# Loading the high parts of q and k beside the offsets' rows from DRAM, and spreading the maximum's tiles over the steps of an attention kernel

## The chip, the cores and the metric

The kernel runs on one core of one Trainium2 chip. The metric is the time of one execution on the device in microseconds (us). The kernel before takes 4030.13 us (median of 3 runs, 4029.91 to 4030.5). One launch does all the work; no other core takes part.

## What is computed

The reference is a pre-activation attention block with relative positions, in fp32, on `x` of 8 images, 32 x 32 tokens, 768 channels (12 heads of 64):

```python
xn  = group_norm(x)                                  # 32 groups
qkv = xn @ qkv_w.T + qkv_b                           # q, k, v: [B, 12, 1024, 64]
rel_h_attn = einsum('bnhwc,hkc->bnhwk', q5, rel_h)   # offsets along rows of the image
rel_w_attn = einsum('bnhwc,wkc->bnhwk', q5, rel_w)   # offsets along columns
bias   = rel_h_attn[..., :, None] + rel_w_attn[..., None, :]
scores = einsum('bnqd,bnkd->bnqk', q, k) * 64**-0.5 + bias
out    = softmax(scores) @ v
return x + out @ proj_w.T + proj_b
```

## The kernel before

**Three phases.** `project_qkv` computes q, k and v of all images and stores q and k in DRAM twice: as a high part (`q_hi_d`, `k_hi_d`) and as what the high part leaves out (`q_lo_d`, `k_lo_d`). `attend`, the phase that the change touches, works on 48 pairs of heads (8 images x 6 pairs; `n` is the pair). `project_out` multiplies by `proj_w` and adds `x`.

**A pair.** A pair has eight steps, one for each block of 128 keys (`kb` 0 to 7), and two heads (`e` 0 and 1). In a step TensorE does, in this order: four "local" matmuls of 17 rows that put the offsets along rows and the negated maximum into `ps_s` (L1015); for each head two products with `k_crossed` and `q_pair` (L1033, `j` = 0) and two with `k_biased` and `q_biased` (`j` = 1); then `values`, eight half-width matmuls with the exponentials of the step before (L1047). `q_biased` and `k_biased` hold on partitions 0 to 63 the high part of q and k, and above them the rows of the offsets along columns. ScalarE takes the exponential of each head's scores (`exp`, L779), GpSimd adds the exponentials up (L682, L685).

**The next pair's maximum.** Between the products, at places 0 to 4 of a step, stand pieces of work for later pairs: 32 "maximum tiles" for pair n + 1 (`max_tile`, L995, one matmul into `aux`, whose two banks alternate) and four offset products for pair n + 2 (`offsets`, L976 and L977). `TILE_AT` lists for each step the (place, bank) of its tiles. VectorE reduces every tile (`row_max`, L862); a tile must wait until the tile before it in the same bank is reduced. When all 32 are reduced, TensorE transposes the maxima (`transpose_max`, L1001, at the start of step 7), VectorE negates them (L873), and the SyncE queue spreads them into `q_local` (`load_max_rows`, L575).

**Copies on ScalarE.** Once a pair, ScalarE copies the high part of k from `k_max` into `k_biased` (`copy_k`, L717, in step 0) and that of q from `q_pair` into `q_biased` (`copy_q`, L723, in step 5). It also copies the offsets out of `aux` (`copy_offs`, L702 and L704), and splits the offsets along columns into a high part (`w_high`, L731, after the second `exp` of step 6); VectorE makes the low part (`w_low`, L833) and the low part of the other offsets (`h_low`, L825).

**The queue of SyncE (SP)** issues nearly all transfers, in the order of the program. In a pair it waits for the scores of the pair before (`s_done`), then issues: `load_pair` (L515, L516), `load_crossed` (L519, L520), `load_local` (L568), `load_w_high` (L524), `load_v` (L527), `load_max_operands` (L548, L549), `store_o` (L579), the first half of the offsets (`store_h`, L532 and L534), and then a chain in which each transfer needs the one before it: `shift_h` of head 0 (L545, waits for that store), `store_h` of head 1 and `store_w` (L537), `load_w` (L560, waits for `store_w`), `shift_h` of head 1, `load_h_high` (L554, waits for the shifts), and at the end `load_max_rows` (L575). What `load_w` brings is what `w_high` waits for on ScalarE. The queue of ScalarE carries a few small transfers of the denominators, and in step 6 `spread_reciprocals`, two broadcasts of 256 KB into `rec` (L757).

**The last pair** has no next pair. In it VectorE splits `proj_w` into high and low parts for `project_out` (`split_wp`, L852 copies, L854 subtracts), adds half of the exponentials (L844), and inverts the denominators of the pair before (`invert_denominators`, L879), for which ScalarE waits in step 5.

Of the kernel before, what the change touches and what calls it, by code (L numbers as in the profile page):

```python
# [374 lines left out]
def attend(nc, qk_hi, qk_lo, v_pairs, rel_tables, one_hots, local_hots, identity, h_scratch, h_shifted, w_scratch, den_scratch,  # L375
# [15 lines left out]
    with ExitStack() as ctx:  # L391
# [56 lines left out]
        k_copied, q_copied = sem("k_copied"), sem("q_copied")  # L448
# [18 lines left out]
        TILE_AT = (((0, 0), (1, 1), (2, 0), (3, 1), (4, 0), (4, 1)),  # L467
# [43 lines left out]
        def _(sp):  # L511
# [94 lines left out]
            load_crossed(0, 0)  # L606
            load_w_high(0, 0)
# [6 lines left out]
            sp.wait_ge(w_lo_done, 2)  # L614
            load_w(1, 1)
            sp.wait_ge(tile_done, 2)
            sp.wait_ge(k_copied, 1)
# [4 lines left out]
            def pair(n, i):  # L622
# [19 lines left out]
                if more:  # L642
# [3 lines left out]
                    sp.wait_ge(w_lo_done, 2 * (n + 2))  # L646
# [43 lines left out]
        def _(act):  # L690
# [22 lines left out]
            def copy_k(n, s):  # L713
                act.wait_ge(max_in, MAX_IN * (n + 1))
                if positive(SCORES * (n - 1)):
                    act.wait_ge(s_done, SCORES * (n - 1))
                nc.scalar.activation(k_biased[s][own[0], :, :], words(k_max[s][own[0], :, :]), ACT.Identity).then_inc(k_copied, 1)  # L717

            def copy_q(n, s, u):
                act.wait_ge(pair_in, 32 * (n + 1))  # L720
                if positive(SCORES * (n - 1)):
                    act.wait_ge(s_done, SCORES * (n - 1))
                nc.scalar.activation(q_biased[s][own[0], :, :], words(q_pair[u][own[0], :, :]), ACT.Identity).then_inc(q_copied, 1)  # L723

            def w_high(n, s):
# [4 lines left out]
                for e in range(2):  # L730
                    nc.scalar.activation(by_row(q_max[s][w_rows, e, :]), w_raw[:, e], ACT.Identity).then_inc(w_hi_done, 1)  # L731

# [33 lines left out]
            copy_k(0, 0)  # L766
            copy_q(0, 0, 0)
# [13 lines left out]
            def pair(n, i):  # L781
                s = i % 2
                more = before(n, NIT - 2)
                for kb in range(KB):
# [3 lines left out]
                    if kb == 1 and more:  # L788
                        copy_offs(n + 2, 0)
# [5 lines left out]
                    if kb == 0 and before(n, NIT - 1):  # L795
                        copy_k(n + 1, 1 - s)
# [5 lines left out]
                    if kb in (2, 3) and more:  # L802
                        copy_offs(n + 2, kb)
                    if kb == 2 and positive(n):
                        load_denominators(n - 1)
                    if kb == 5 and before(n, NIT - 1):
                        copy_q(n + 1, 1 - s, (i + 1) % 3)
# [6 lines left out]
        def _(dve):  # L814
# [13 lines left out]
            def w_low(n, s, e):  # L828

                dve.wait_ge(w_hi_done, 2 * n + e + 1)  # L830
                if positive(SCORES * (n - 1)):
                    dve.wait_ge(s_done, SCORES * (n - 1))
                nc.vector.tensor_tensor(by_row(q_biased[s][w_rows, e, :]), w_raw[:, e],  # L833
                                        words(by_row(q_max[s][w_rows, e, :])), ALU.subtract).then_inc(w_lo_done, 1)
# [12 lines left out]
            def split_wp(k):  # L847
                if k == 0:
                    dve.wait_ge(k_copied, NIT)
                    dve.wait_ge(w_in, 32 * NIT)  # L850
                dve.wait_ge(wp_in[k % 4], 16 * (k // 4 + 1))
                nc.vector.tensor_copy(wp_hi[:, k, :], wp_slots[k % 4]).then_inc(wp_hi_done, 1)  # L852
# [43 lines left out]
            for e in range(2):  # L896
                w_low(0, 0, e)
# [9 lines left out]
            def pair(n, i):  # L907
# [8 lines left out]
                for kb in range(KB):  # L916
                    first, end = FIRST_TILE[kb], FIRST_TILE[kb + 1]
                    if kb == 1:
# [3 lines left out]
                        tiles(first + 2, end)  # L922
                    elif kb == 2:
# [3 lines left out]
                        tiles(first + 1, end)  # L927
                        if before(n, NIT - 1):
                            w_low(n + 1, 1 - i % 2, 0)
                        if more:  # L930
                            h_low(n + 2, 2)
                    else:
                        tiles(first, end)
                        if kb == 3 and before(n, NIT - 1):
                            w_low(n + 1, 1 - i % 2, 1)
                        if kb == 3 and more:
                            h_low(n + 2, 3)
# [4 lines left out]
                    if kb == 4 and positive(n):  # L942
                        invert_denominators(n - 1)
# [15 lines left out]
        def _(pe):  # L959
# [19 lines left out]
            def max_tile(n, s, t, place, kb):  # L979
# [11 lines left out]
                if t == FIRST_TILE[4] + 1 and before(n, NIT - 1):  # L991
# [26 lines left out]
            def scores(n, i, e, kb, j):  # L1018
# [3 lines left out]
                if kb == 0 and e == 0:  # L1022
                    if j == 0:
                        pe.wait_ge(crossed_in, 32 * (n + 1))
                    else:
                        pe.wait_ge(k_copied, n + 1)
                        pe.wait_ge(q_copied, n + 1)
# [300 lines left out]
```

## Time and profile before

| | |
|---|---|
| median of 3 runs | 4030.13 us |
| the profiled execution, its own time | 4032.18 us |
| its span in the profile | 4030.4 us |
| TensorE (PE) busy | 3857.6 us, 96% |
| VectorE (DVE), ScalarE (ACT), GpSimd (POOL) busy | 49%, 46%, 43% |
| granted TensorE clock, mean | 0.987 of full speed |
| `project_qkv` | to about 1224 us |
| `attend` | about 1224 to 3621 us |
| `project_out` | from 3621 us |

The profiled execution lasts 1.8 us longer than its span, and is 2.05 us above the median. TensorE is busy nearly all the time in all three phases, so what counts is how long its work takes where engines hold one another up. Times in the rows are microseconds from the span's start. A "wait" names the engine and line that ended it.

### The profile page before, as it was taken

The page shows a single profiled execution, that of the slowest core. Times are in us where ns is not written, and L with a number is a line of the kernel's source. Part 1 is how long each engine was busy: PE and PEld are TensorE (multiplying, and loading weights), DVE is VectorE, ACT ScalarE, POOL GpSimd, SP SyncE. Part 2 cuts the span into 40 slices and gives each one's busy share as a digit, 9 for nine tenths or more (in the row PEclk, how much of TensorE's full clock was granted, in tenths as well). Part 3 has the DMA queues.
Part 4 walks back from the last instruction along what each step waited for, and adds up shares of the span by engine and source line. Part 5 has one row for each costly group of instructions (what it writes and reads, how often), then busy time and mean ns, then how long its engine had stood idle before and what let it go on. Part 6 is the DMA issues. An engine that isn't in the chain of part 4 may idle for free. (4 is left out here: it accounts for less than half of the span.)

```text
span 4030.4 us, 48079 instructions
## 1 busy us (share of the span) xinstructions
PE 3857.6 (96%) x17552; PEld 2550.2 (63%) x17552; DVE 1978.3 (49%) x2614; ACT 1841.3 (46%) x1902; POOL 1728.7 (43%) x675
## 2 busy tenths in 40 slices
PE   6999999999995999999999999999999999979999
PEld 5889889889883545554555455555555555537887
DVE  5222222222213666666666666666666666663332
ACT  3211211212114666666666666666666666631111
POOL 1000000000000777777777777777777777750000
PEclk9999999999996999999999999999999999989999
DMA  5333333333337777777777777777777777725554
GB/s 204 111 133 135 127 121 130 138 114 125 114 110 163 152 175 175 166 174 167 171 166 169 173 171 169 175 174 169 174 166 169 168 168 173 167 78 198 188 190 159
DMA packets 522534, 631.46 MB, mean 157 GB/s; under 512 B 291772, under 2 KB 344380, under 8 KB 516600
## 3 DMA queue, kind: packets, MB, share of 16 engines
q1 hardware_dynamic: 500928, 603.39, 57.6%
q10 hardware_dynamic: 21432, 25.81, 2.6%
q8 instruction: 102, 1.67, 0.2%
q14 instruction: 72, 0.59, 0.1%
HBM read 362.48 MB, written 277.59 MB: 159 GB/s over the span
## 5 line engine op out<-in xcount | busy, mean ns | idle before, releaser
L685 POOL TENSOR_TENSOR prob_sum<-prob_sum,prob 128x1024 f32<-128x1024 f32 x570 | 1492.9, 2649 | 159.1 <-ACT prob L779 158.8
L862 DVE TENSOR_REDUCE half_max<-aux 128x1 f32<-128x512 f32 x1504 | 1018.9, 689 | 644.4 <-PE aux L995 637.9
L779 ACT ACTIVATE prob<-ps_s 128x1024 f32<-128x1024 f32 x768 | 776.4, 1025 | 741.2 <-PE ps_s L1033 640.5
L1047 PE MATMUL ps_o<-prob,v 128*64 128x512 f32 x3072 | 743.7, 605 | 0.0
L995 PE MATMUL aux<-shared 128*128 128x512 f32 x1504 | 657.0, 437 | 56.9 <-DVE offs_low L825 23.9
L666 POOL MEMSET offs<- 128x128 f32 x1 | 0.2, 205 | 1198.0 <-POOLq L67 1198.0
L1033 PE MATMUL ps_s<-q_pair,k_crossed 128*128 128x512 f32 x1536 | 487.2, 398 | 0.0
L1033 PE MATMUL ps_s<-q_biased,k_biased 128*128 128x512 f32 x1536 | 480.6, 394 | 0.0
L995 PEld LDWEIGHTS aux<-shared 128*128 128x128 f32 x1504 | 281.6, 187 | 306.2 <-DVE half_max L862 146.9
L347 PE MATMUL ps_qkv<-x_hi,w_hi 128*128 128x512 f32 x1152 | 449.8, 390 | 9.7 <-issue 9.2
L347 PE MATMUL ps_qkv<-x_lo,w_hi 128*128 128x512 f32 x1152 | 449.1, 390 | 0.0
L347 PE MATMUL ps_qkv<-x_hi,w_lo 128*128 128x512 f32 x1152 | 449.0, 390 | 0.0
L682 POOL TENSOR_TENSOR prob_sum<-prob 128x1024 f32<-128x1024 f32 x95 | 226.4, 2403 | 502.4 <-PE aux L1066 424.5
L1047 PEld LDWEIGHTS ps_o<-prob,v 128*64 128x64 f32 x3072 | 186.4, 136 | 335.8 <-issue 326.6
L206 ACT ACTIVATE out_slots<-ps_qkv,bias 128x512 fp32r<-128x512 f32 x192 | 132.1, 688 | 570.0 <-PE ps_qkv L347 570.0
L305 DVE SCALAR_TENSOR_TENSOR out_slots<-ps_qkv,bias,out_slots 128x512 fp32r<-128x512 f32 x192 | 143.0, 748 | 494.0 <-ACT out_slots L206 493.8
L1258 PE MATMUL ps_y<-o_hi,shared 128*128 128x512 f32 x1152 | 356.2, 390 | 23.9 <-DVE o_lo L1220 23.9
L1033 PEld LDWEIGHTS ps_s<-q_biased,k_biased 128*128 128x128 f32 x1536 | 289.8, 189 | 60.4
L1033 PEld LDWEIGHTS ps_s<-q_pair,k_crossed 128*128 128x128 f32 x1536 | 288.5, 191 | 49.3 <-issue 2.4
L1015 PEld LDWEIGHTS ps_s<-q_local,k_local 17*128 17x128 f32 x1536 | 74.9, 182 | 325.7 <-issue 281.7
L1258 PEld LDWEIGHTS ps_y<-o_hi,shared 128*128 128x128 f32 x1152 | 217.1, 188 | 70.0 <-DVE o_lo L1220 24.8
L357 PE MATMUL ps_qkv<-w_hi,x_hi 128*128 128x384 f32 x768 | 257.4, 335 | 1.2 <-DVE w_lo L242 1.2
(85 smaller groups left out, 4291.3 us busy)
## 6 DMA issues: line engine op xcount, KB each, us to landing
q_hi_d<-out_slots SPq DMA_DIRECT2D x96, 256.0 KB, 2.1
q_lo_d<-out_slots SPq DMA_DIRECT2D x96, 256.0 KB, 2.3
k_hi_d<-out_slots SPq DMA_DIRECT2D x96, 256.0 KB, 2.1
k_lo_d<-out_slots SPq DMA_DIRECT2D x96, 256.0 KB, 2.3
v_d<-out_slots SPq DMA_DIRECT2D x128, 192.0 KB, 2.1
q_pair<-q_hi_d SPq DMA_DIRECT2D x48, 512.0 KB, 4.9
q_pair<-q_lo_d SPq DMA_DIRECT2D x48, 512.0 KB, 6.5
shared<-q_hi_d SPq DMA_DIRECT2D x48, 512.0 KB, 14.7
```

Source lines behind the costliest of these rows:

```text
L206: nc.scalar.activation(out_hi[:, s, :].bitcast(F32R), ps[:, g % BANKS, :], ACT.Identity, bias=bias[:, g:g + 1]).then_inc(hi_out, 1)
L305: nc.vector.scalar_tensor_tensor(out_lo[:, s, :].bitcast(F32R), ps[:, g % BANKS, :], bias[:, g:g + 1], out_hi[:, s, :], ALU.add, ALU.subtr ...
L347: last_mm = nc.tensor.matmul(out, w[:, k, cols], x[:, h, k, :], start=(k == 0 and j == 0), stop=(k == CB - 1 and j == 2))
L357: last_mm = nc.tensor.matmul(out, x[:, h, k, toks], w[:, k, cols], start=(k == 0 and j == 0), stop=(k == CB - 1 and j == 2))
L682: nc.gpsimd.tensor_tensor(prob_sum[:, e, :], prob[:, e, 0, :], prob[:, e, 1, :], ALU.add).then_inc(sums[e], 1)
L685: nc.gpsimd.tensor_tensor(prob_sum[:, e, :], prob_sum[:, e, :], prob[:, e, kb % SLOTS, :], ALU.add).then_inc(sums[e], 1)
L779: nc.scalar.activation(prob[:, e, kb % SLOTS, :], ps_s[:, e, :], ACT.Exp).then_inc(exp_done, 1)
L862: nc.vector.reduce_max(half_max[:, t:t + 1], aux[:, BANK[t] * HALF:(BANK[t] + 1) * HALF], AX_X).then_inc(max_done, 1)
L995: mm = nc.tensor.matmul(aux[:, bank], q_max[s][:, e, qb * P:(qb + 1) * P], k_max[s][:, e, half * HALF:(half + 1) * HALF], start=True, stop ...
L1033: mm = nc.tensor.matmul(ps_s[:, e, cols], k[:, e, keys], q[:, e, cols], start=False, stop=(j == 1))
L1047: mm = nc.tensor.matmul(ps_o[own[e], cols], v[s][:, kb, own[e]], prob[:, e, kb % SLOTS, cols], start=(kb == 0), stop=(kb == KB - 1))
L1258: mm = nc.tensor.matmul(ps[:, g, :], w[:, k, cols], o[:, h, k, :], start=(k == 0 and j == 0), stop=(k == CB - 1 and j == 2))
```

## The change

In `attend`, and nowhere else:

- `copy_k` and `copy_q` go. In their place SP issues two transfers more for each pair, `load_biased`, 512 KB each, right after `load_crossed`; TensorE waits for them (`biased_in`) where it waited for the copies. SP no longer waits for `k_copied` before `load_max_operands`.
- `TILE_AT` is laid out anew. There is a place 5, behind `values` and ahead of the local matmuls of the next step. No step has two tiles at place 4 any more.
- `transpose_max` moves from the start of step 7 (behind its local matmuls) to the end of step 6 (ahead of them).
- `w_low` is cut into halves: four pieces in steps 0, 1, 1 and 2, for two in steps 2 and 3. `h_low` and `invert_denominators` move a little within their steps.
- `copy_offs` of the fourth offset product moves from behind the second `exp` of step 3 to ahead of it.
- In the last pair ScalarE makes the high parts of `proj_w` (`copy_wp`), and VectorE only subtracts.

```diff
-        TILE_AT = (((0, 0), (1, 1), (2, 0), (3, 1), (4, 0), (4, 1)),
+        TILE_AT = (((0, 0), (1, 1), (2, 0), (3, 1), (4, 0), (5, 1)),
                    ((0, 0), (1, 1), (3, 1)),
-                   ((1, 1), (3, 1)),
-                   ((0, 1), (2, 1), (4, 1)),
-                   ((0, 1), (1, 0), (2, 1), (3, 0), (4, 1), (4, 0)),
-                   ((0, 1), (1, 0), (2, 1), (3, 0), (4, 1), (4, 0)),
-                   ((0, 1), (1, 0), (2, 1), (3, 0), (4, 1), (4, 0)),
+                   ((1, 1), (3, 1), (5, 1)),
+                   ((1, 1), (3, 1), (5, 1)),
+                   ((0, 0), (1, 1), (2, 0), (3, 1), (4, 0), (5, 1)),
+                   ((0, 0), (1, 1), (2, 0), (3, 1), (4, 0), (5, 1)),
+                   ((0, 0), (1, 1), (2, 0), (3, 1), (4, 0)),
...
+            def load_biased(n, s):
+                sp.dma_start(words(k_biased[s][own[0], :, :]), both(k_hi_d, n)).then_inc(biased_in, 16)
+                sp.dma_start(words(q_biased[s][own[0], :, :]), both(q_hi_d, n)).then_inc(biased_in, 16)
...
                     load_crossed(n + 1, 1 - s)
+                    load_biased(n + 1, 1 - s)
...
                     sp.wait_ge(tile_done, TILES * (n + 1) + 1)
-                    sp.wait_ge(k_copied, n + 2)
...
-            def copy_k(n, s):
-            def copy_q(n, s, u):
...
+            def copy_wp(k):
...
+                nc.scalar.activation(wp_hi[:, k, :], wp_slots[k % 4], ACT.Identity).then_inc(wp_hi_done, 1)
...
-                    if kb == 1 and more:
-                        copy_offs(n + 2, 0)
+                    if kb in (1, 3) and more:
+                        copy_offs(n + 2, 0 if kb == 1 else 3)
...
+                    elif kb == 4:
+                        tiles(first, first + 5)
+                        if positive(n):
+                            invert_denominators(n - 1)
+                        tiles(first + 5, end)
...
-                    if kb == 4 and positive(n):
-                        invert_denominators(n - 1)
...
-                if kb == KB - 1 and before(n, NIT - 1):
-                    transpose_max(n + 1)
                 fill(0)
...
+                fill(5)
                 if kb == 1 and positive(n):
                     denominators(n - 1)
+                if kb == KB - 2 and before(n, NIT - 1):
+                    transpose_max(n + 1)
                 if kb < KB - 1:
                     local_scores(n, s, kb + 1)
```

How instructions now stand, at two places. First the queue of SP in a pair, from the second load of `k_crossed` on; before:

```order
L520 DMA k_crossed<-k_hi_d 64x2x1024
L568 DMA q_local<-h_shifted_d 16x4x512 x4
L524 DMA q_biased<-shared 32x2048
L527 DMA v<-v_d 128x1024
L548 DMA shared<-q_hi_d 64x2x1024
L549 DMA shared<-k_hi_d 64x2x1024
```

and with the change:

```order
L520 DMA k_crossed<-k_hi_d 64x2x1024
L523 DMA k_biased<-k_hi_d 64x2x1024
L524 DMA q_biased<-q_hi_d 64x2x1024
L572 DMA q_local<-h_shifted_d 16x4x512 x4
L528 DMA q_biased<-shared 32x2048
L531 DMA v<-v_d 128x1024
L552 DMA shared<-q_hi_d 64x2x1024
L553 DMA shared<-k_hi_d 64x2x1024
```

Two loads stand ahead of everything that follows in the pair. Second, TensorE from the last products of step 6 to the first of step 7; before:

```order
L1033 MATMUL ps_s<-q_biased,k_biased 128x512 x2
L995 MATMUL aux<-shared 128x512 x2
L1047 MATMUL ps_o<-prob,v 64x512 x4
L1015 MATMUL ps_s<-q_local,k_local 128x512 x4
L1001 MATMUL aux<-ident,mx 128x128
```

and with the change:

```order
L1037 MATMUL ps_s<-q_biased,k_biased 128x512 x2
L1000 MATMUL aux<-shared 128x512
L1051 MATMUL ps_o<-prob,v 64x512 x4
L1006 MATMUL aux<-ident,mx 128x128
L1020 MATMUL ps_s<-q_local,k_local 128x512 x4
```

One tile stands ahead of the values where there were two, and the transpose stands ahead of the local matmuls. In steps 0, 2, 3, 4 and 5 a tile stands where the transpose stands here.

## Rows read from the trace of the kernel before

**Rows 1.** The pair's transpose (L1001); duration min/median/max in ns, first and last start

```profile
L1001 PE MATMUL aux<-ident,mx x48: 327/328/447, 1292.4 to 3559.1; 128*128 128x128 f32 x48
```

**Rows 2.** TensorE in order of time, one pair; start, length, instructions, idle before

```profile
2001.53 0.98 PE L995 MATMUL aux<-shared 128*128 128x512 f32 x2
2002.43 1.94 PE L1047 MATMUL ps_o<-prob,v 128*64 128x512 f32 x8
...
2030.04 0.40 PE L995 MATMUL aux<-shared 128*128 128x512 f32 x1
2030.27 0.62 PE L1033 MATMUL ps_s<-q_biased,k_biased 128*128 128x512 f32 x2
2030.82 1.94 PE L1047 MATMUL ps_o<-prob,v 128*64 128x512 f32 x8
...
2041.77 0.50 PE L995 MATMUL aux<-shared 128*128 128x512 f32 x1 [0.36 <-DVE half_max L862]
...
2047.54 0.47 PE L995 MATMUL aux<-shared 128*128 128x512 f32 x1 [0.47 <-DVE offs_low L825]
```

**Rows 3.** SP queue's own waits, 1450 to 3500 us: us, times, longest

```profile
SPq L545 <- DMA h_d<-offs_low: 408.0, 43, 10.6
...
SPq L575 <- DVE mx_t L873: 229.3, 42, 6.9
```

**Rows 4.** Stretch with the long transfers of a pair: busy us per engine, clock, DMA share

```profile
2022.00:2046.00 24.00, 23.54 (x110) 12.02 (x108) 15.54 (x19) 17.50 (x19) 14.91 (x7) 1.00 1.03 228
```

**Rows 5.** Transfers issued from 1450 to 3500 us: KB each, median us to landing

```profile
rec<-rec_d ACTq DMA_DIRECT2D x84, 256.0 KB, 4.1
...
q_pair<-q_lo_d SPq DMA_DIRECT2D x42, 512.0 KB, 6.5
k_crossed<-k_lo_d SPq DMA_DIRECT2D x42, 512.0 KB, 8.3
k_crossed<-k_hi_d SPq DMA_DIRECT2D x42, 512.0 KB, 10.3
...
shared<-h_shifted_d SPq DMA_DIRECT2D x42, 256.0 KB, 3.1
```

**Rows 6.** Issues of the SP queue in order of time, the same pair

```profile
2055.93 0.33 SPq L560 DMA_DIRECT2D offs_low<-w_d  x1
2056.30 1.28 SPq L545 DMA_DIRECT2D h_shifted_d<-h_d  x2
```

**Rows 7.** ScalarE in order of time, the same pair

```profile
2042.42 1.03 ACT L779 ACTIVATE prob<-ps_s 128x1024 f32<-128x1024 f32 x1 [2.18 <-DMA den_d<-den]
...
2060.77 1.11 ACTq L757 DMA_DIRECT2D rec<-rec_d  x2
...
2063.14 4.02 ACT L731 ACTIVATE shared<-offs_low 32x1024 fp32r<-32x1024 f32 x2
2067.19 1.94 ACT L779 ACTIVATE prob<-ps_s 128x1024 f32<-128x1024 f32 x2
```

**Rows 8.** Transfers issued from 3503 to 3509 us, the last of their kinds

```profile
rec<-rec_d ACTq DMA_DIRECT2D x2, 256.0 KB, 5.1
...
shared<-h_shifted_d SPq DMA_DIRECT2D x1, 256.0 KB, 5.2
```

**Rows 9.** ScalarE in order of time, ahead of the first pair

```profile
1261.71 1.91 ACT L717 ACTIVATE k_biased<-shared 64x2048 fp32r<-64x2048 f32 x1
...
1265.44 0.59 ACT L702 ACTIVATE offs<-aux 64x512 fp32r<-64x512 f32 x1
```

**Rows 10.** TensorE in the last pair, the local matmuls of steps 4 to 7

```profile
3581.42 0.51 PE L1015 MATMUL ps_s<-q_local,k_local 17*128 17x512 f32 x4
...
3585.76 0.51 PE L1015 MATMUL ps_s<-q_local,k_local 17*128 17x512 f32 x4
...
3594.56 0.80 PE L1015 MATMUL ps_s<-q_local,k_local 17*128 17x512 f32 x4 [4.36 <-ACT prob L779]
...
3600.99 0.50 PE L1015 MATMUL ps_s<-q_local,k_local 17*128 17x512 f32 x4
```

More of the change, by code:

```diff
@@ L447, in attend @@
         w_hi_done, w_lo_done = sem("w_hi_done2"), sem("w_lo_done")
[L448 removed]
+        biased_in = sem("biased_in")
         tile_done, max_done, max_ready, max_t_ps, max_t_done = (
@@ L606, in _ @@
             load_crossed(0, 0)
+            load_biased(0, 0)
             load_w_high(0, 0)
@@ L645, in pair @@
                     store_h(n + 2, s, 1)
-                    sp.wait_ge(w_lo_done, 2 * (n + 2))
+                    sp.wait_ge(w_lo_done, 4 * (n + 2))
                     store_w(n + 2, s)
@@ L731, in w_high @@
                     nc.scalar.activation(by_row(q_max[s][w_rows, e, :]), w_raw[:, e], ACT.Identity).then_inc(w_hi_done, 1)
+            def copy_wp(k):
+                if k == 0:
+                    act.wait_ge(tile_done, TILES * NIT)
+                    act.wait_ge(w_in, 32 * NIT)
+                    act.wait_ge(w_lo_done, 4 * NIT)
+                act.wait_ge(wp_in[k % 4], 16 * (k // 4 + 1))
+                nc.scalar.activation(wp_hi[:, k, :], wp_slots[k % 4], ACT.Identity).then_inc(wp_hi_done, 1)
             def copy_denominators(n):
@@ L794, in pair @@
                     exp(n, kb, 1)
-                    if kb == 0 and before(n, NIT - 1):
-                        copy_k(n + 1, 1 - s)
                     if kb == 0 and positive(n):
@@ L801, in pair @@
                         store_denominators(n - 1)
-                    if kb in (2, 3) and more:
-                        copy_offs(n + 2, kb)
+                    if kb == 2 and more:
+                        copy_offs(n + 2, 2)
+                    if n == NIT - 1 and 0 < kb < KB - 1:
+                        copy_wp(kb - 1)
                     if kb == 2 and positive(n):
                         load_denominators(n - 1)
-                    if kb == 5 and before(n, NIT - 1):
-                        copy_q(n + 1, 1 - s, (i + 1) % 3)
                     if kb == 6 and more:
@@ L826, in h_low, with w_low @@
                                         ALU.subtract).then_inc(h_lo_out, 1)
[L828 to L834, printed above, removed]
+            def w_low(n, s, e, half):
+                if half == 0:
+                    dve.wait_ge(w_hi_done, 2 * n + e + 1)
+                    if positive(SCORES * (n - 1)):
+                        dve.wait_ge(s_done, SCORES * (n - 1))
+                hs = slice(half * HS // 2, (half + 1) * HS // 2)
+                nc.vector.tensor_tensor(by_row(q_biased[s][w_rows, e, :])[:, hs, :], w_raw[:, e, hs, :],
+                                        words(by_row(q_max[s][w_rows, e, :]))[:, hs, :], ALU.subtract).then_inc(w_lo_done, 1)
             def last_sum(kb):
@@ L896, in _ @@
             for e in range(2):
-                w_low(0, 0, e)
+                for half in range(2):
+                    w_low(0, 0, e, half)
             for c in range(4):
@@ L917, in pair @@
                     first, end = FIRST_TILE[kb], FIRST_TILE[kb + 1]
-                    if kb == 1:
+                    low = lambda e, half: w_low(n + 1, 1 - i % 2, e, half) if before(n, NIT - 1) else None
+                    if kb == 0:
+                        tiles(first, first + 5)
+                        low(0, 0)
+                        tiles(first + 5, end)
+                    elif kb == 1:
                         tiles(first, first + 2)
@@ L922, in pair @@
                         tiles(first + 2, end)
+                        low(0, 1)
+                        low(1, 0)
                     elif kb == 2:
@@ L926, in pair @@
                             h_low(n + 2, 1)
-                        tiles(first + 1, end)
-                        if before(n, NIT - 1):
-                            w_low(n + 1, 1 - i % 2, 0)
+                        tiles(first + 1, first + 2)
+                        low(1, 1)
+                        tiles(first + 2, end)
                         if more:
                             h_low(n + 2, 2)
+                    elif kb == 3:
+                        tiles(first, first + 2)
+                        if more:
+                            h_low(n + 2, 3)
+                        tiles(first + 2, end)
+                    elif kb == 4:
+                        tiles(first, first + 5)
+                        if positive(n):
+                            invert_denominators(n - 1)
+                        tiles(first + 5, end)
                     else:
                         tiles(first, end)
[L934 to L937, printed above, removed]
                     if last and kb > 0:
@@ L990, in max_tile @@
                     pe.wait_ge(den_out, n - 1)
-                if t == FIRST_TILE[4] + 1 and before(n, NIT - 1):
+                if t == FIRST_TILE[4] and before(n, NIT - 1):
                     pe.wait_ge(offs_out, 8 * (n + 2))
```

23 lines of the change are left out of this document (3 added, 20 removed).

## Prediction

> **What bounds the kernel now.** First the table in the section on time: TensorE is busy 96% of the span, so look for what makes its work longer. Then the pair's transpose [rows 1]: the 48 transposes start between 1292.4 and 3559.1 us, so a pair takes 2266.7 / 47 = 48.2 us, and everything that repeats in a pair counts some 44 times (the first and last pairs differ). Then TensorE's timeline [rows 2]: in a pair it stands still for a tile that VectorE has not reduced (0.36 us at 2041.77) and for one that waits for the offsets (0.47 us at 2047.54), and two tiles in a row at a step's end cost more than one: from the first of the two to the values, 2001.53 to 2002.43, is 0.90 us, where two ordinary products take 0.55 us (2030.27 to 2030.82).
>
> Then the queue that feeds it. SP waits 408.0 / 43 = 9.5 us a pair for the first half of the offsets to be stored, and 229.3 / 42 = 5.46 us at the very end for the negated maximum [rows 3]. The second wait is SP's whole slack: without it SP would come round in 48.2 - 5.46 = **42.75 us**. The first wait is for the transfers themselves: from 2022 to 2046 us the DMA share is 1.03, so the long loads of a pair keep all engines full, one behind the other [rows 4]. So two rings run side by side: TensorE at 48.2 us, and SP's at 42.75 us, in which the stretch of long loads is followed by a chain of short transfers, each waiting for the last.
>
> **The change, TensorE's side.** The four doubled tiles (steps 0, 4, 5, 6) go: 4 x (0.90 - 0.55) = 1.40 us less [rows 2]. Five tiles now stand at place 5, between two kinds of matmul. Going over from full matmuls to the values adds about 0.10 us: the 0.55 us are one product of 0.23, the step from 2030.04 to 2030.27, and one of 0.32 [rows 2]. A tile at place 5 adds one such passage; no row shows it, so its price lies between 0 and the 0.35 us that a doubled tile costs over ordinary ones. I take 0.10, the nearest row: + 0.5. The waits at 2041.77 and 2047.54 go, since banks alternate, the low part of w no longer stands between VectorE's reductions there, and the fourth offsets are copied one exponential earlier: - (0.36 + 0.47), and about 0.2 for two restarts, - 1.0 in all. New waits: the fourth copies now stand between the two exponentials of step 3, and the first of these is held to 2042.42 by a store of the denominators, 2.18 us, which no edit touches [rows 7]; I estimate 0.4 us late at the next local matmuls, between 0 and the whole 1.03 of an exponential. And at the pair's end ScalarE is last: the split of w (2063.14, 4.02 us) and the two exponentials of step 7 (1.94) end at 2069.13 [rows 7]. TensorE, with one tile less and no doubled one ahead of it, comes there about 0.4 us sooner and waits, so I take that much of the gain back (between 0 and 0.4). Sum: -1.4 + 0.5 - 1.0 + 0.4 + 0.4 = **-1.1 us**, 47.1 us a pair. The halves of w's low part cost the same VectorE time as before; VectorE is half idle, which hides them. The copies of k and q leave ScalarE where it was waiting anyway.
>
> The Trainium skill's page "TensorEngine Tiling (Array Packing)", section "Key Properties", speaks against place 5: changing the tiling mode drains the array. By it a tile there would cost its full 0.40 us, against 0.33 by my reading; that is some 0.35 us a pair more, which SP's ring would hide. No run here shows which it is.
>
> **The change, SP's side.** Two loads of 512 KB stand in the full stretch, ahead of the offsets' store. Loads there land one after another: by [rows 5], the first k_crossed 8.3 us after its issue, the load ahead of it 6.5, the one behind it 10.3, with 0.64 us from issue to issue (two take 1.28 us) [rows 6]. That is 2.44 and 2.64 us each; two cost 4.9 to 5.3, I take **5.0 us**. Nothing covers them: the share is 1.03, and SP's 9.5 us wait is for that very stretch. Their 1.3 us of issue is hidden in that wait. Below 4.9 us only idle engine time would help, which that row excludes. So SP's ring becomes 42.75 + 5.0 = 47.75 us, longer than TensorE's 47.1. **SP becomes the bound**: the loads take 5.0 us of the 5.46 us of slack, TensorE's own gain takes the rest, and TensorE waits, by way of the offsets' columns, which land 5.0 us later (issued at 2055.93, about 3 us on the way as the other load of 256 KB [rows 5]), for the split of w on ScalarE, at the end of a pair.
>
> One meeting is new. The later chain, load_w and two shifts, moves from 2055.93 to 2057.6 to some 5 us later, 2060.9 to 2062.6 [rows 6], just where ScalarE issues two broadcasts of 256 KB, 2060.77 to 2061.88 [rows 7]. When such broadcasts met one 256 KB load once before, it took 5.2 us for its usual 3.1, and they 5.1 for 4.1 [rows 8, 5]. The chain's delay is thus between 0 (it is ahead) and 2.1 us a pair. The split of w, which waits for load_w, also shifts TensorE's step 6 in the queue's time, by my estimate 0.7 us later, so that the broadcasts come mostly behind the shifts: I take 0.3. Ring: **48.05 us**.
>
> **Once each.** Ahead of the first pair, two copies of 3.73 us (1261.71 to 1265.44) go from the chain that leads to the first maxima [rows 9], but the loads that the first pair waits for land 5 us later: I take -2.5, between 0 and -3.7. In the last pair TensorE stands 4.36 us, because ScalarE waits for inverted denominators that stand behind VectorE's work on proj_w; and the step that follows takes 6.43 us (3594.56 to 3600.99) where one takes 4.34 (3581.42 to 3585.76) [rows 10]. Inverting now comes ahead of that step's work and the copies are ScalarE's: -4.4 - 2.1 = -6.5, 0 if something else holds that pair. Together **-9.0 us**.
>
> **Sum.** 44 x (48.05 - 48.22) = -7.5, with -9.0 is -16.5 us. The profiled execution, 4032.2 us, would be 4015.7; the median stands 2.05 us lower: **4013.6 us**. A measurement of this kernel can tell about 0.2% (8 us) from no change.
>
> **Rivals.** *The chain meets the broadcasts in full* (slower). Place: shifts of head 1 against the broadcasts of step 6. For it: the two stretches overlap in the rows above almost to the tenth. Against it: TensorE may shift out of the way, and a request that is ahead is not held up. Price: 1.5 us a pair, three quarters of the 2.1 seen; 47.75 + 1.5 = 49.25, 44 x 1.03 - 9 = +36, **4066 us**. It decides from 0.86 us on, where 44 x (48.61 - 48.22) - 9 = +8. The page "DMA: Bandwidth & Descriptors" of the Trainium skill, section "Queues, rings and completion order", says that each engine takes turns between queues; by that rule both would be late, and the trace agrees with its 5.2 and 5.1 us.
>
> *The loads are hidden* (faster): SP's ring stays below TensorE's, at 47.1 us. For it: the slack is 5.46 us, and the loads 4.9 to 5.3. Against it: TensorE's own gain of 1.1 us takes as much from that slack. 44 x (47.1 - 48.22) - 9 = -58, **3972 us**.
>
> *Nothing moves*: a delay of 0.5 to 0.86 us leaves 4022 to 4038 us.
>
> **Chances.** The forecast (delay under 0.5 us, 4000 to 4022) 0.40; the meeting in full 0.30; in between 0.20; hidden 0.10. The range takes in the forecast, what lies between, half of the hidden case and most of the meeting: 3974 to 4068 us. Faster by over 0.2%: 0.40 + 0.10 = 0.50; within 0.2%: 0.20; slower: 0.30. The forecast's own range is 4000 to 4022.
>
> **What would show it.** Right: SP no longer waits for the negated maximum (5.46 us a pair now); its wait for the first half of the offsets' store grows by about 5; transposes are 47.7 to 48.3 us apart; TensorE's waits are gathered at the local matmuls of step 0, behind ScalarE's split of w, which itself waits for the offsets' columns; no doubled tiles; the 4.36 us in the last pair are gone. The slower rival shows in shifts of head 1 that take over 1 us longer from issue to landing than now, and in pairs of 49 us. It is wrong if SP still waits some us for the maximum, or if TensorE stands elsewhere, as at step 3 or 4 for the denominators.

## The result, and the profile after

The changed kernel takes **4130.4 us** (median of 4 runs, 4126.5 to 4133.8) against 4030.3 us (4 runs, 4029.9 to 4031.8): ratio 1.0247, 95% interval 1.023 to 1.0265. It is slower by 2.5%, where 4013.6 us was predicted and 4068 was the upper end. The profiled execution spans 4126.0 us, 95.6 more than before. One execution of a kernel below ("later, small broadcasts"), 5898.6 us at a granted clock of 0.59, is left out of its range.

The pair's transpose comes first again; the row answers to [rows 1].

```profile
L1006 PE MATMUL aux<-ident,mx x48: 328/329/447, 1290.1 to 3660.1; 128*128 128x128 f32 x48
```

A pair now takes (3660.1 - 1290.1) / 47 = 50.42 us instead of 48.23. The 47 of them cost 103 us; ahead of the first transpose 2.3 us are gained. From the last transpose to the first product of the output stage it takes 68.0 us instead of 74.2 (3660.06 to 3728.05, against 3559.06 to 3633.23): 6.2 us gained there. So what was to be gained once was gained, and the loss is in the pairs.

The waits from 1450 to 3500 us, of the changed kernel: engine, line, what it waited for, us in total, times, longest. The last two rows are the SP queue's own waits and answer to [rows 3].

```profile
ACT prob L777 <- DMA den_d<-den: 111.7, 26, 5.1
PE ps_s L1020 <- ACT prob L777: 103.3, 81, 3.1
...
SPq L549 <- DMA h_d<-offs_low: 565.9, 41, 15.1
SPq L579 <- DVE mx_t L866: 106.8, 38, 4.0
```

The same view of the kernel before, rows that were not shown above:

```profile
ACT prob L779 <- DMA den_d<-den: 68.0, 34, 2.8
...
PE ps_s L1015 <- ACT prob L779: 1.4, 6, 0.3
```

SP's wait for the offsets' store has grown from 9.5 to 565.9 / 41 = 13.8 us a pair, 4.3 more, about as predicted. But SP still waits 106.8 / 41 = 2.6 us a pair for the negated maximum: SP's ring takes 50.42 - 2.6 = 47.8 us and **does not bound**. The new row is the second: TensorE stands at its local matmuls (L1020) for ScalarE's exponentials, 103.3 us in some 40 pairs, where it stood 1.4 us before. And ScalarE's wait for the denominators' store has grown in length, from at most 2.8 to 5.1 us. Where that is shows in one pair. ScalarE of the changed kernel in order of time (start, length, what it does, idle before):

```profile
1606.66 0.53 ACTq L741 DMA_DIRECT2D den_d<-den  x1
...
1616.21 0.32 ACTq L745 DMA_DIRECT2D den_cols<-den_d  x1
1616.65 1.02 ACT L777 ACTIVATE prob<-ps_s 128x1024 f32<-128x1024 f32 x1 [4.19 <-DMA den_d<-den]
1617.58 0.58 ACT L706 ACTIVATE offs<-aux 64x512 fp32r<-64x512 f32 x1
1618.18 1.04 ACT L708 ACTIVATE offs<-aux 64x512 f32<-64x512 f32 x1
1619.24 1.02 ACT L777 ACTIVATE prob<-ps_s 128x1024 f32<-128x1024 f32 x1
```

and TensorE in the same stretch:

```profile
1615.81 1.94 PE L1051 MATMUL ps_o<-prob,v 128*64 128x512 f32 x8
1617.68 0.50 PE L1000 MATMUL aux<-shared 128*128 128x512 f32 x1
1620.32 0.50 PE L1020 MATMUL ps_s<-q_local,k_local 17*128 17x512 f32 x4 [2.14 <-ACT prob L777]
1620.75 0.69 PE L1000 MATMUL aux<-shared 128*128 128x512 f32 x1
1621.24 1.05 PE L1037 MATMUL ps_s<-q_pair,k_crossed 128*128 128x512 f32 x2
1622.10 0.63 PE L1000 MATMUL aux<-shared 128*128 128x512 f32 x1
1622.52 1.05 PE L1037 MATMUL ps_s<-q_biased,k_biased 128*128 128x512 f32 x2
...
1624.51 0.39 PE L1000 MATMUL aux<-shared 128*128 128x512 f32 x1
```

The store of the denominators (8 KB) is issued at 1606.66; ScalarE can issue their load only at 1616.21, 9.55 us later. In the median pair this is 9.3 us, against 7.4 before. Everything behind it on ScalarE waits: the first exponential of step 3 to 1616.65, the copies of the fourth offsets, which now stand between the two exponentials, and the second exponential, which ends at 1620.26. At 1620.32 TensorE starts the local matmuls of step 4, which wait for all exponentials of step 3. It has stood 2.14 us; in [rows 7] ScalarE's wait for the same store was 2.18 us, here 4.19. Then it costs more: the products behind it follow each other every 0.42 us (1622.10 to 1622.52) instead of every 0.23, until 1624.5. The busy time by stretch of the changed kernel shows why (us of each engine, granted clock, DMA share):

```profile
1611.00:1617.60 6.60, 6.60 (x31) 3.01 (x27) 3.50 (x5) 2.38 (x4) 5.36 (x2) 1.00 1.02 203
1617.60:1626.00 8.40, 6.26 (x22) 4.09 (x22) 4.42 (x7) 4.24 (x6) 6.00 (x3) 0.80 0.68 196
1626.00:1645.00 19.00, 18.55 (x86) 9.35 (x83) 11.33 (x17) 10.45 (x9) 14.43 (x7) 1.00 0.71 160
```

The granted clock is 1.00 on both sides and 0.80 in the stretch of that wait: for some products behind it, it was at its lower level, 1.2 GHz. That happened behind 34 of the 43 waits at this place between 1330 and 3500 us, which were 1.5 to 3.1 us long.

The account of a pair, from the means of 45 pairs (all but the first and the last) between the same instructions of TensorE before and after:

| part of the pair | us |
|---|---|
| doubled tiles | -1.44 |
| waits for VectorE and for the offsets (steps 3 and 4) | -1.32 |
| five tiles at place 5, 0.43 each, where one costs 0.23 elsewhere | +1.0 |
| local matmuls of step 0, behind the split of w | +0.37 |
| local matmuls of step 4 | +2.10 |
| lower clock behind them | +1.3 |
| transpose and the rest | +0.35 |
| sum (48.22 to 50.60) | +2.4 |

### The profile page after: what moved, and what is told of

It is laid out like the page before. It is cut to its first block and busy times, and to the rows that moved or that the text cites. A ratio compares the mean times of both kernels' runs of the same rounds, so it can differ in the third digit from the quotient of the medians.

```text
span 4126.0 us, 47989 instructions
## 1 busy us (share of the span) xinstructions
PE 3907.1 (95%) x17552; PEld 2595.5 (63%) x17552; DVE 1998.5 (48%) x2704; ACT 1672.0 (41%) x1812; POOL 1622.0 (39%) x675
## 5 line engine op out<-in xcount | busy, mean ns | idle before, releaser
L689 POOL TENSOR_TENSOR prob_sum<-prob_sum,prob 128x1024 f32<-128x1024 f32 x570 | 1381.5, 2441 | 371.3 <-ACT prob L777 371.0
L855 DVE TENSOR_REDUCE half_max<-aux 128x1 f32<-128x512 f32 x1504 | 1037.2, 690 | 580.5 <-PE aux L1000 576.6
L1000 PE MATMUL aux<-shared 128*128 128x512 f32 x1504 | 676.8, 450 | 2.0 <-DVE half_max L855 1.9
L1037 PE MATMUL ps_s<-q_pair,k_crossed 128*128 128x512 f32 x1536 | 512.5, 416 | 0.0
L1000 PEld LDWEIGHTS aux<-shared 128*128 128x128 f32 x1504 | 295.0, 196 | 335.7 <-issue 247.5
L1037 PE MATMUL ps_s<-q_biased,k_biased 128*128 128x512 f32 x1536 | 499.2, 407 | 0.0
L1037 PEld LDWEIGHTS ps_s<-q_biased,k_biased 128*128 128x128 f32 x1536 | 303.1, 197 | 65.8
L1020 PE MATMUL ps_s<-q_local,k_local 17*128 17x512 f32 x1536 | 195.3, 496 | 116.6 <-ACT prob L777 114.0
```

What stands on the lines that cost most here:

```text
L689: nc.gpsimd.tensor_tensor(prob_sum[:, e, :], prob_sum[:, e, :], prob[:, e, kb % SLOTS, :], ALU.add).then_inc(sums[e], 1)
L855: nc.vector.reduce_max(half_max[:, t:t + 1], aux[:, BANK[t] * HALF:(BANK[t] + 1) * HALF], AX_X).then_inc(max_done, 1)
L1000: mm = nc.tensor.matmul(aux[:, bank], q_max[s][:, e, qb * P:(qb + 1) * P], k_max[s][:, e, half * HALF:(half + 1) * HALF], start=True, stop ...
L1020: nc.tensor.matmul(ps_s[:, g // 2, g % 2 * HALF:(g % 2 + 1) * HALF], k_local[rows, keys], q_local[s][rows, NVAR - 1 - kb // 2, :], start=T ...
L1037: mm = nc.tensor.matmul(ps_s[:, e, cols], k[:, e, keys], q[:, e, cols], start=False, stop=(j == 1))
```

## The experiments

The theory after the result: the two added loads let the denominators' store land some 2 us later. ScalarE waits for it in order, and holds TensorE at step 4. SP's ring is second. The rivals: the place of the copies on ScalarE is the cause, whatever the store does; the loads cost by their bytes, wherever they stand; the ring and the broadcasts bound, and the wait at step 4 only follows. "Slack" is SP's wait for the negated maximum, and its ring is the pair less that. "Pair" below is (last - first start of the transposes) / 47; "store to load" is the median time from the issue of the denominators' store to that of their load, 7.4 us before the change and 9.3 after.

| kernel | us, median (range) | ratio to before, 95% interval | pair, us | store to load, us |
|---|---|---|---|---|
| copy back | 4087.8 (4080.0 to 4094.9) | 1.0141 (1.0123 to 1.0158) | 49.50 | 9.4 |
| denominators loaded later | 4096.3 (4093.8 to 4098.6) | 1.0157 (1.014 to 1.0174) | 49.82 | 9.4 |
| no added loads | 3988.2 (3986.8 to 3990.4) | 0.9892 (0.9875 to 0.9908) | 47.39 | 7.2 |
| only the added loads | 4109.4 (4102.7 to 4116.9) | 1.0186 (1.0169 to 1.0203) | 50.05 | 9.7 |
| loads behind the offsets' store | 3984.9 (3983.4 to 3989.7) | 0.9889 (0.9872 to 0.9905) | 47.40 | 7.1 |
| one load | 4034.1 (4030.8 to 4039.0) | 1.0008 (0.9999 to 1.0018) | 48.43 | 8.3 |
| later, small broadcasts | 4029.0 (4027.0 to 4035.8) | 0.9993 (0.9983 to 1.0003) | 48.49 | 9.4 |
| small broadcasts | 4129.3 (4124.6 to 4133.0) | 1.0246 (1.0229 to 1.0263) | 50.39 | 9.3 |
| only the loads, behind the store | 4030.2 (4028.3 to 4032.8) | 0.9994 (0.9984 to 1.0004) | 48.22 | 7.4 |
| behind the store, w split in halves | 3964.2 (3962.0 to 3965.2) | 0.9828 (0.981 to 0.9846) | 47.00 | 7.4 |

**1. The fourth copies back behind the second exponential of step 3.**

```diff
-                    if kb in (1, 3) and more:
-                        copy_offs(n + 2, 0 if kb == 1 else 3)
+                    if kb == 1 and more:
+                        copy_offs(n + 2, 0)
...
-                    if kb == 2 and more:
-                        copy_offs(n + 2, 2)
+                    if kb in (2, 3) and more:
+                        copy_offs(n + 2, kb)
```

> The change, with the fourth copy of the offsets put back behind the second exponential of step 3. Theory (the store of the denominators): ScalarE waits in step 2 for that store to land, and what stands behind this wait is late; the copy between the two exponentials adds 1.6 us to it. Put back, the 2.1 us wait of TensorE at the local matmuls of step 4 shrinks to about 0.5, some 1.2 us of it comes back at the first tile of step 4, which waits for the copies, and the clock drop after the long wait goes: 48.8 to 49.2 us a pair, 4040 to 4070 us. Rival (SP's ring of transfers sets the pace): no change, 4120 to 4135 us. Rival (the tiles at place 5 cost it): no change either.

Measured 4087.8 us: 43 less than the changed kernel, above the range expected. The store is as late as before (9.4 us), so the copies' place is a part of the price and not the cause. The wait at the local matmuls of step 4 falls to some 0.5 us, but the first tile of step 4, which needs the offsets, then stands about 1.1 us. The clock was expected to stay up, and did not: it still falls 17 times between 1330 and 3500 us (34 times in the changed kernel), and the products of step 4 take 0.6 us a pair longer for it. That is much of what lies above the range.

**2. The denominators loaded a step later,** so that ScalarE's wait for the store is behind step 3.

```diff
-                    if kb == 2 and positive(n):
+                    if kb == 3 and positive(n):
                         load_denominators(n - 1)
```

> The change, with ScalarE's wait for the denominators' store (and the load behind it) moved from the end of step 2 to the end of step 3. Theory (the store of the denominators): exponentials and copies of step 3 run when their scores are ready, the 2.1 us wait and the clock drop go, 47.2 to 48.5 us a pair, 3985 to 4040 us; the load of the denominators then comes about 1.5 us later, and VectorE may wait up to 1 us for it in step 4. Rival (SP's ring): 49 us a pair or more, over 4060 us.

Measured 4096.3 us, a miss: the rival on SP's ring has it. The wait at step 4 is gone, and short pairs (from 47.3 us) alternate, without a fixed rhythm, with long ones (to 54.0 us). The waits of this kernel:

```profile
PE ps_s L1020 <- ACT prob L777: 76.1, 34, 4.6
...
ACT shared L723 <- DMA offs_low<-w_d: 63.3, 23, 4.3
...
SPq L579 <- DVE mx_t L866: 13.1, 8, 2.5
```

SP's slack is 13.1 / 41 = 0.3 us a pair, so its ring, 49.5 us, bounds; TensorE stands at step 0, for exponentials behind the split of w, which itself waits for w's load. This is the chain that the prediction described. So the denominators' wait is what bounds the changed kernel, but taking it off TensorE's path gives back only 34 of the 142 us that lie between the changed kernel and the one without the loads (experiment 3); then the ring holds the kernel.

**3. The change without the added loads:** ScalarE copies k and q as before, all else as in the changed kernel.

```diff
-                    load_biased(n + 1, 1 - s)
...
+                    if kb == 0 and before(n, NIT - 1):
+                        copy_k(n + 1, 1 - s)
...
+                    if kb == 5 and before(n, NIT - 1):
+                        copy_q(n + 1, 1 - s, (i + 1) % 3)
```

> The change without its two loads: ScalarE copies the high parts of k and q as before, all else of the change stays. Theory (the store of the denominators is late because it stands behind more transfers): the store lands some 2 us sooner, the wait at step 4 shrinks to 0.2 to 0.5 us and the clock stays up: 47.2 to 48 us a pair, 3985 to 4020 us. Rival (the new order of tiles and copies costs it by itself): no change, 4110 us or more.

Measured 3988.2 us, as expected: 1.1% faster than before. All of the loss comes with the exchange of the copies for the loads, and the rest of the change, the spread of the tiles above all, is worth 0.84 us a pair.

**4. The loads alone,** in the kernel before the change, in place of its copies; tiles and w's low parts where they were.

```diff
                     load_crossed(n + 1, 1 - s)
+                    load_biased(n + 1, 1 - s)
...
-                        copy_k(n + 1, 1 - s)
...
-                        copy_q(n + 1, 1 - s, (i + 1) % 3)
```

> The kernel before with the two loads in place of ScalarE's copies, and nothing else of the change. Theory (the store of the denominators): it lands about 2 us later here too; the second exponential of step 3 and the fourth copies come late, and with them the local matmuls and the waiting tile of step 4: 49.4 to 50.2 us a pair, 4085 to 4120 us. Rival (the loads alone are harmless, the order makes the loss): 4010 to 4035 us. Rival (SP's ring): 47.8 to 48.3 us a pair, no change.

Measured 4109.4 us, within the range expected. From store to load it is now 9.7 us, and ScalarE waits 168.2 us for the store in the stretch where it waited 68.0. But this kernel does not part the store from SP's ring, as its waits show:

```profile
PE ps_s L1001 <- DMA q_local<-mx_t: 24.5, 31, 1.7
...
SPq L579 <- DVE mx_t L859: 8.7, 4, 2.6
```

SP's slack is 8.7 / 41 = 0.2 us a pair, so its ring, 49.8 us, bounds here too, far above the 48.3 at most that I had given that rival; and TensorE even waits for what SP loads last. On the mean TensorE stands 0.7 us longer than before ahead of step 0, behind the split of w, and 1.0 us ahead of step 4.

**5. The loads behind the first store of the offsets,** in the changed kernel: the same transfers on the same queue, issued some 16 us later (18.4 us behind the pair's first load, where it was 2.7).

```diff
                     load_crossed(n + 1, 1 - s)
-                    load_biased(n + 1, 1 - s)
...
                     store_h(n + 2, s, 0)
+                if before(n, NIT - 1):
+                    load_biased(n + 1, 1 - s)
+                if more:
                     shift_h(n + 2, s, 0)
```

> Fixed part used for all four, from the changed kernel: 4130.4 - 45 x 50.60 = 1853 us; mean pair = (time - 1853)/45. Edit: the two added loads are issued behind the first store of the offsets' high rows instead of in front of the local loads, so that the denominators' store no longer has them ahead of it; SyncE's ring keeps all its transfers. Theory (the store of the denominators lands later behind the two added loads, and that delays the local matmuls of step 4): the load of the denominators is issued about 7.2 us after their store (9.4 in the changed kernel), ScalarE's wait for it falls from 115.7 to below 70 us, TensorE's wait at the local matmuls of step 4 to below 0.6 us a pair; then SyncE's ring bounds, between its 47.75 us and the 49.8 that the kernel with the later load of the denominators showed: 4000 to 4095 us. Rival A (the wait comes from the place of the copies on ScalarE, whatever the store does): 4080 to 4100 with the store at 7.2 us and the wait at step 4 still about 2. Rival B (the loads cost the same wherever they stand, by their bytes): 4120 to 4140, store at 9.4.

Measured **3984.9 us**, below even the range expected: slower by 2.5% became faster by 1.1% (0.9872 to 0.9905) with the same bytes and the same instructions. The waits of this kernel:

```profile
PE ps_s L1022 <- ACT prob L779: 23.7, 51, 0.9
...
ACT prob L779 <- DMA den_d<-den: 17.1, 7, 2.6
...
SPq L549 <- DMA h_d<-offs_low: 319.1, 43, 8.5
...
SPq L579 <- DVE mx_t L868: 101.0, 43, 3.2
```

ScalarE's wait for the store falls from 111.7 to 17.1 us, TensorE's at the local matmuls from 103.3 to 23.7. The same place of the pair reads now, on ScalarE

```profile
1591.81 0.53 ACTq L743 DMA_DIRECT2D den_d<-den  x1
...
1599.05 0.32 ACTq L747 DMA_DIRECT2D den_cols<-den_d  x1
1599.49 1.02 ACT L779 ACTIVATE prob<-ps_s 128x1024 f32<-128x1024 f32 x1 [1.89 <-PE ps_s L1039]
```

and on TensorE

```profile
1602.85 0.49 PE L1002 MATMUL aux<-shared 128*128 128x512 f32 x1
1603.41 0.50 PE L1022 MATMUL ps_s<-q_local,k_local 17*128 17x512 f32 x4
1603.84 0.51 PE L1002 MATMUL aux<-shared 128*128 128x512 f32 x1
1604.18 0.63 PE L1039 MATMUL ps_s<-q_pair,k_crossed 128*128 128x512 f32 x2
```

From store to load it is 7.24 us; from the tile at place 5 to the local matmuls 0.56 us, where it was 2.64; and the products behind them follow at full clock. SP's ring does not bound either: its slack is 101.0 / 43 = 2.35 us, the ring 47.40 - 2.35 = 45.05. Behind the store the two loads cost it 45.05 - 42.75 = 2.3 us, where they cost 47.8 - 42.75 = 5.05 in front. Rival A fell, since the copies stand where the change put them, and rival B too. That the ring would take over was in my own expectation, and fell with them.

**6. One load:** k from DRAM, q copied by ScalarE.

```diff
-                sp.dma_start(words(q_biased[s][own[0], :, :]), both(q_hi_d, n)).then_inc(biased_in, 16)
...
+                    if kb == 5 and before(n, NIT - 1):
+                        copy_q(n + 1, 1 - s, (i + 1) % 3)
```

> Edit: only k's high part is loaded again from DRAM; q's is copied by ScalarE in step 5 as before the change. One load fewer in the burst. Theory (the delay of the denominators' store grows with what is queued ahead of it): the load of the denominators comes about 8.3 us after their store, half way between 7.15 (no load) and 9.4 (both); the wait at the local matmuls of step 4 lies between 0.2 and 2.1 us; SyncE's ring is 45.3 and bounds nothing; mean pair 47.6 to 49.2: 3995 to 4067 us. Rival (a threshold: any added load costs all of it): over 4090. Rival (only both together cost anything): 3985 to 3995.

Measured 4034.1 us and 8.3 us from store to load, as expected: the delay grows with the loads ahead, by 1.1 us for the first and 1.0 for the second. The price grows faster: 1.04 us a pair for the first, 1.99 for the second.

**7. and 8. Small broadcasts,** with and without the edit of 2.

```diff
-                    src = bass.AP(rec_scratch.tensor, e * T, [[0, D], [1, T]])
-                    act.dma_start(rec[own[e], :], src).then_inc(rec_in, 16)
+                    src = bass.AP(rec_scratch.tensor, e * T, [[0, 8 if n else D], [1, T]])
+                    act.dma_start(rec[e * D:e * D + (8 if n else D), :], src).then_inc(rec_in, 16)
```

> Edit: the load of the denominators moved to the end of step 3 (as in the earlier run, 4096 us), and the reciprocals broadcast to 8 of each 64 rows from the second pair on (this leaves work out: 56 of 64 rows of the reciprocals stay as the first pair wrote them). Theory (with the wait for the denominators gone, SyncE's ring bounds, and what it exceeds 47.75 us by is the broadcasts' 0.5 MB that its last shifts meet): the ring fits into 47.4 to 47.9, alternation gone: 3985 to 4010 us. Rival (the excess comes from something else than the broadcasts, as the wait of w's split for its load): 4080 to 4100 as without the small broadcasts.

> Edit: the changed kernel with the small broadcasts alone (leaves out the same work). Theory (in the changed kernel itself the wait for the denominators bounds, not the ring): 4110 to 4135 us, the wait at the local matmuls of step 4 still about 2 us. Rival (the ring and the broadcasts bound the changed kernel too, the wait at step 4 only follows from it): below 4060.

With the later load 4029.0 us, between theory and rival, so neither holds as it stood: the broadcasts account for 67 of the 4096 us (1.3 us a pair), and the rest is not theirs. The alternation stays too (pairs of 47.1 to 51.8 us). SP's slack there is 0.15 us a pair:

```profile
SPq L579 <- DVE mx_t L866: 6.2, 7, 1.6
```

So the ring with small broadcasts takes 48.49 - 0.15 = 48.3 us, 0.5 above the 47.8 of the changed kernel (the profiled execution is 6.8 us above the median, 0.15 us a pair of that). In the changed kernel itself the small broadcasts change nothing, 4129.3 us: there neither ring nor broadcasts bound.

**9. The loads alone, behind the store,** in the kernel before the change.

```diff
                     store_h(n + 2, s, 0)
+                if before(n, NIT - 1):
+                    load_biased(n + 1, 1 - s)
+                if more:
                     shift_h(n + 2, s, 0)
...
-                        copy_k(n + 1, 1 - s)
...
-                        copy_q(n + 1, 1 - s, (i + 1) % 3)
```

> Edit: the kernel before the change with the two added loads in place of ScalarE's copies, its tiles and w's low parts where they were, and the loads behind the first store of the offsets' high rows. With the loads in front of the local loads the same kernel took 4109 us. Theory (the loads cost by what they stand in front of, not by their bytes): mean pair back to about 48.2 (48.22 before), the load of the denominators about 7.2 us after their store, and the tail and prologue some 8 us shorter: 4010 to 4035 us. Rival (without the spread tiles the loads cost by their bytes wherever they stand): 4085 to 4120.

Measured 4030.2 us and a pair of 48.22, as expected: 79 us less than with the loads in front, and no different from before. Well placed, the exchange of copies for loads neither costs nor gains; this run does not part the two. Behind the store both limits of kernel 4 are gone: ScalarE waits 66.5 us for the store, and SP's slack is back at 135.2 / 42 = 3.2 us a pair.

**10. Kernel 5 with w's split in two halves,** the second behind step 7's exponentials.

```diff
-                    if kb == 6 and more:
-                        w_high(n + 2, s)
+                    if kb in (6, 7) and more:
+                        w_high(n + 2, s, (kb - 6,))
...
-                    pe.wait_ge(w_hi_done, 2 * (n + 1))
+                    pe.wait_ge(w_hi_done, 2 * n + 1)
...
+                if t == 2 * KB:
+                    pe.wait_ge(w_hi_done, 2 * (n + 1))
```

> Edit: the changed kernel with the added loads behind the first store of the offsets' high rows (3984.9 us), and ScalarE's split of w's high part in two: the first half behind the exps of step 6, the second behind those of step 7; TensorE waits for the second half only at the first tile that reads it. Theory (what TensorE still loses a pair is 0.4 to 0.5 us at the local matmuls of step 0, which wait for exps that stand behind that split): that wait falls by 0.3 to 0.4 us, pair 47.0 to 47.1: 3965 to 3975 us. Rival (the second half's 2 us now delay the first exps of the next pair and TensorE waits at its second step instead): 3983 to 4000.

Measured **3964.2 us**, 1.7% faster than before (0.981 to 0.9846) and the fastest here. The waits of this kernel:

```profile
PE ps_s L1025 <- ACT prob L780: 6.6, 13, 1.6
```

TensorE's wait for exponentials goes from 23.7 to 6.6 us in the stretch, and the pair gets 0.4 us shorter, as the theory had it; the time is 0.8 us below its range.

## Why the prediction was wrong, step by step

**The step that failed** is this: "the first of these is held to 2042.42 by a store of the denominators, 2.18 us, which no edit touches [rows 7]; I estimate 0.4 us late at the next local matmuls". No edit touches the store, but the loads touch when it lands. The prediction put two loads of 512 KB into the full stretch of transfers and followed SP's own queue through it, but not the other transfer under way there, the store of the denominators on ScalarE's queue. Late by 2 us, that store cost 2.10 us instead of 0.4 at step 4, more than the 1.03 that I had as its upper bound, and then 1.3 us of lower clock, for which the sum had no term. With these 3.0 us in it the sum for TensorE is 50.1 us, near the 50.4 measured. In the changed kernel the mechanism is shown from both sides: with the loads taken away (3) or moved (5) the store is punctual again and the wait at step 4 goes, with one load (6) both are half way; and with the store as late as ever but ScalarE's wait for it moved (2), the wait at step 4 goes too. What holds the store back is not shown. The prediction did name it as what would prove it wrong: "if TensorE stands elsewhere, as at step 3 or 4 for the denominators". It had no chance of its own among the rivals.

**TensorE's other terms.** The doubled tiles gave 1.44 us (predicted 1.40). The two waits gave 1.32 (1.0). Step 0 cost 0.37 (0.4), and experiment 10 shows that it was the split of w. Place 5 cost 0.20 a tile above an ordinary product, not 0.10: five of them 1.0, not 0.5. With a punctual store step 4 loses only 0.20 us (kernel 5). With these terms and the 0.35 us of the account's last part a pair is 47.4 us, and kernel 5 takes 47.40, where my sum was 47.1. On place 5 the prediction's other reading was nearer, 0.40 us for such a tile; the trace has 0.43. It rests on the Trainium skill's page "TensorEngine Tiling (Array Packing)", section "Key Properties", by which a change of the tiling mode drains the array. The trace agrees with the price; that a drain makes it, no run shows.

**SP's ring.** Predicted 47.75 us before any meeting, read 47.8 in the changed kernel, where it does not bound. By their landings, reckoned as for [rows 5], the two loads take 11.8 - 10.1 + 0.65 = 2.35 and 14.4 - 11.8 + 0.65 = 3.25 us (transfers of the changed kernel issued from 1450 to 3500 us, median us to landing last):

```profile
k_crossed<-k_hi_d SPq DMA_DIRECT2D x40, 512.0 KB, 10.1
k_biased<-k_hi_d SPq DMA_DIRECT2D x40, 512.0 KB, 11.8
q_biased<-q_hi_d SPq DMA_DIRECT2D x40, 512.0 KB, 14.4
```

That is 5.6 us, 0.6 over my 5.0; the wait for the offsets' store has grown by 4.3. The term was right within that, and "SP becomes the bound" was wrong, since TensorE's own pair had become longer. Once the denominators' wait is out of the way (2) it does bound, at 49.5 us, near the 49.25 of the slower rival and not at the 48.05 of the forecast. The rival's mechanism is in it: with small broadcasts it is 1.2 us less (7). So this term was too small as well: even with a punctual exponential the loads in front would have made the kernel slower, as kernel 2 is by 1.6%. "Only idle engine time would help, which that row excludes" holds for the stretch of [rows 4] and no further: 16 us later in the pair the same loads cost the ring 2.3 us (5).

**The rivals.** That the loads are hidden (3972 us) failed by their place, not by their bytes: kernel 5, with the same loads, comes within 13 us of it. The slower rival had the sign; in the changed kernel it is not what bounds (8: 4129.3 us with small broadcasts), and it comes to bear only in kernel 2.

**Once each.** -2.5 was predicted ahead of the first pair, -2.3 measured; -6.5 in the last pair, -6.2 measured. The local matmuls of the last pair, which answer to [rows 10], now stand 4.4 us apart, and no wait is left:

```profile
3683.02 0.51 PE L1020 MATMUL ps_s<-q_local,k_local 17*128 17x512 f32 x4
...
3687.39 0.51 PE L1020 MATMUL ps_s<-q_local,k_local 17*128 17x512 f32 x4
...
3691.76 0.51 PE L1020 MATMUL ps_s<-q_local,k_local 17*128 17x512 f32 x4
...
3696.11 0.50 PE L1020 MATMUL ps_s<-q_local,k_local 17*128 17x512 f32 x4
```

## What to carry to other kernels

Before transfers are added to a full stretch, list every transfer of every queue that is under way in it, and for each the engine that waits for it in order and what stands behind that wait; a store of 8 KB decided here over two loads of 512 KB. Where a load is issued can matter more than that it is: the same two loads were worth 145 us between one place and the other, so try a new load behind the transfers that others wait for, not only where its neighbours stand. When one limit is taken away, look how near the next one is: here the ring (49.5 us in kernel 2) stood 0.9 us behind the wait. And when a wait on TensorE is priced, look whether its clock falls behind it.

## What the runs showed of the hardware

- A small store on another queue is held up by the loads under way, but by less than their own time. In the median pair its first packets move 5.6 us after its issue with no added load ahead (5 and 3; 5.8 before the change), 6.7 with one (6), 8.2 with two (the changed kernel): 1.0 to 1.5 us for each load of 512 KB, which by the landings above takes 2.35 to 3.25 us itself. The store overtakes part of what was queued before it: in the pair shown it has landed by 1616.21, while v's load, issued 7.6 us ahead of it at 1599.08, lands at 1618.2. The page "DMA: Bandwidth & Descriptors" of the Trainium skill, section "Queues, rings and completion order", has each engine take turns between queues; that agrees with the overtaking, and leaves the rest of the delay open. What holds the packets back is not to be seen in these traces.
- A wait of some 2 us in the midst of products can take the granted clock from 1.00 to its lower level for the products behind it: in the changed kernel 34 of 43 waits of 1.5 to 3.1 us did, 1.3 us a pair on the mean. With one load (6) it was 6 of 18 waits of over 1 us. The waits of 0.4 us before the change did not (1.00 in [rows 4]).
- A tile between the values and the local matmuls takes 0.43 us, one among other full products 0.23, and one ahead of the values 0.33.
